# Four fused layers on eight cores: another order of the steps on every engine, keys made by POOL, and a plain f32 output projection in layer L1

### What does this kernel compute?

```python
def attention_L0_L3(x, bias, mask, ...):
    xn = layernorm(x, g_in)
    q = (xn @ Wq) * scale;  k, v = split(xn @ Wkv)      # one null key and value ahead of them
    sim = q @ k.T + bias;   sim = where(causal and mask, sim, -max)
    return layernorm((softmax(sim) @ v) @ Wo, g_out)

def attention_L1(x, mask, ...):
    xn = ln(x, g_norm)
    q, k = l2norm(q) * q_scale, l2norm(k) * k_scale
    sim = q @ k.T * 8.0 + rel_pos_bias(n, w0, b0, g0, w1, b1, g1, w2, b2)
    return ln((softmax(masked(sim)) @ v) @ Wout, g_out)

x = x + attention_L0(x);  x = x + attention_L1(x);  x = x + mixture_L2(x);  x = x + attention_L3(x)
```

### Which lines change?

The plan now has three parts for each step, and each item has its bank written in it. PE does part 0, the output projection of tile s-2, part 1, the transposes of the probabilities of tile s-1, and part 2; pr has two buffers. ACT takes the probabilities behind its first or both exponentials. The two halves of the query norms ("qs") come ahead of the transposes, and DVE's query_norms behind its sums. The keys of L1 are made by POOL in the even step, and their transpose ("kT") is the last item of the next step. The output projection in L1 is one plain f32 product of oT_plain with the raw weight: no rounding and no low parts of either. w_down lands in a buffer of its own.

```diff
+def odd_step(m):
+
+    norms = cosine(2 * m - 2)
+    return [[("xT", m, 0, 0)] + [("qs", m - 1, 0, 1)] * norms,
+            [("qs", m - 1, 1, 0)] * norms + [("kv", m, 0, 1)],
+            [("q", m, 0, 0), ("kvt", m, 0, 1)] + [("kT", m - 1, 0, 0)] * norms]
+
+
+def even_step(m):
+
+    return [[], [("q", m, 1, 0)], [("q", m, 2, 0), ("q", m, 3, 1)]]
+
+
 def schedule():
-    plan = {PRO: [("xT", 0, 0), ("kv", 0, 0), ("q", 0, 0), ("kvt", 0, 0), ("q", 0, 1), ("q", 0, 2), ("q", 0, 3)],
-            0: [("xT", 1, 0), ("kv", 1, 0), ("q", 1, 0), ("kvt", 1, 0), ("q", 1, 1), ("q", 1, 2)]}
-    for m in range(2, MOE_TILES // 2):
-        roots = [[("qs", m - 1, n)] if cosine(2 * m - 2) else [] for n in range(2)]
-        plan[2 * m - 3] = ([("xT", m, 0), ("q", m - 1, 3), ("kv", m, 0)] + roots[0]
-                           + [("q", m, 0), ("kvt", m, 0)] + roots[1])
-        plan[2 * m - 2] = [("q", m, 1)] + ([("kT", m, 0)] if cosine(2 * m) else []) + [("q", m, 2)]
-    plan[1] += [("pos", 0, 0)]
-    plan[2] = [("pos", 1, 0)] + plan[2]
-    plan[4] = [("pos", 2, 0)] + plan[4] + [("pos", 3, 0)]
-    plan[6] = [("rows", 0, 0)] + plan[6] + [("rows", 1, 0)]
-    m = MOE_TILES // 2
-    plan[2 * m - 3] = [("q", m - 1, 3), ("qs", m - 1, 0), ("qs", m - 1, 1)]
-    plan[MOE] = [("xT", m, 0), ("xT", m + 1, 0)]
-    plan[END] = [("kv", m, 0), ("q", m, 0), ("kvt", m, 0), ("q", m, 1), ("q", m, 2), ("q", m, 3)]
-    plan[2 * m] = [("kv", m + 1, 0), ("q", m + 1, 0), ("kvt", m + 1, 0), ("q", m + 1, 1), ("q", m + 1, 2)]
+    plan = {PRO: [[], [], [("xT", 0, 0, 0), ("kv", 0, 0, 1), ("q", 0, 0, 0), ("kvt", 0, 0, 1),
+                           ("q", 0, 1, 0), ("q", 0, 2, 1), ("q", 0, 3, 0)]],
+            0: [[("xT", 1, 0, 0)], [], [("kv", 1, 0, 1), ("q", 1, 0, 0), ("kvt", 1, 0, 1), ("q", 1, 1, 0), ("q", 1, 2, 1)]],
+            1: [[("xT", 2, 0, 0)], [("q", 1, 3, 1), ("kv", 2, 0, 0)], [("q", 2, 0, 0), ("kvt", 2, 0, 1)]],
+            2: even_step(2)}
+    half = MOE_TILES // 2
+    for m in range(3, half):
+        plan[2 * m - 3], plan[2 * m - 2] = odd_step(m), even_step(m)
+    for at, entry in ((1, ("pos", 0, 0, 0)), (2, ("pos", 1, 0, 0)), (4, ("pos", 2, 0, 0)), (5, ("pos", 3, 0, 0))):
+        plan[at][2].append(entry)
+    m = NT // 2 + 1
+    plan[NT - 1] = [[("rows", 0, 0, 1), ("xT", m, 0, 0), ("qs", m - 1, 0, 1)], [("qs", m - 1, 1, 0), ("kv", m, 0, 1)],
+                    [("rows", 1, 0, 0), ("q", m, 0, 1), ("kvt", m, 0, 0), ("kT", m - 1, 0, 1)]]
+    plan[MOE_TILES - 3] = [[("qs", half - 1, 0, 1)], [("qs", half - 1, 1, 0)], [("kT", half - 1, 0, 0)]]
...
-        wo_parts = split("wo", [P, NP, D])
+        wo_first_part = sb("wo_high", [P, NP, D], F32R)
+        with nc.sbuf_tensor("w_down_landing", [P, NP, D], F32) as w_down_landing:
+            pass
+        wo_parts = [wo_first_part, sb("wo_low", [P, NP, D], F32R)]
...
-            pr = attention("pr", [P, NP, 2, S])
+            pr = attention("pr", [P, 2, NP, 2, S])
             prT = attention("prT", [P, NP, P])
+            with nc.sbuf_tensor("oT_plain", [P, NP, P], F32) as oT_plain:
+                pass
...
             for k in range(KC):
                 sp.dma_start(w_gate[:, k], a["L2_cond_w_gate"][:, k * P:(k + 1) * P, :].rearrange("e p m -> p e m")
                              ).then_inc(w_gate_landed, 16)
-            for half in range(2):
-                sp.wait_ge(wo_split[half], 2)
+            sp.wait_ge(y_done, NT)
             sp.dma_start(w_down, a["L2_cond_w_down"].rearrange("e m n -> m e n")).then_inc(w_down_landed, 16)
 
...
-                        behind = MOE if s == MOE_TILES - 1 else s + 1
-                        earlier = in_bank_before(len(ALL_ITEMS) if s == LAST else items_until(behind), 1)
-                        pe.wait_ge(item_free[1], earlier)
+                        earlier = (len(ALL_ITEMS) if s == LAST else items_until(MOE) if s == MOE_TILES - 1
+                                   else items_until_transposes(s + 1))
+                        pe.wait_ge(item_free[1], in_bank_before(earlier, 1))
                         if s == MOE_TILES - 2 or s == MOE_TILES - 1:
                             pe.wait_ge(front_free, KC)
                     for n in range(half * NP // 2, (half + 1) * NP // 2):
-                        last = nc.tensor.transpose(prT_ps[:, n, :], pr[:, n].rearrange("p k j -> p (k j)"), ident[:, :])
+                        last = nc.tensor.transpose(prT_ps[:, n, :], pr[:, s % 2, n].rearrange("p k j -> p (k j)"), ident[:, :])
...
+            def wait_taken(s):
+                if cosine(s):
+                    pe.wait_ge(oT_high, 2 * s + 2)
+                else:
+                    pe.wait_ge(oT_ready, low_outs(s))
...
-                n_layer, first = s // NT, s % NT == 0
+                first = s % NT == 0
                 if s == 0:
                     pe.wait_ge(logits_ready, 1)
-                if first:
-                    pe.wait_ge(wo_high, 2 * n_layer + 2)
+                if first and cosine(s):
+                    pe.wait_ge(w_rest_landed["L1"], REST_LOADS)
+                elif first:
+                    pe.wait_ge(wo_high, 2 * ROUNDED.index(layer(s)) + 2)
                 pe.wait_ge(oT_high, 2 * s + 2)
                 if s == LAST:
                     pe.wait_ge(item_free[0], in_bank_before(len(ALL_ITEMS), 0))
                 elif s:
                     pe.wait_ge(y_taken, s)
+                if cosine(s):
+                    for n in range(NP):
+                        last = nc.tensor.matmul(y_bank(s), oT_plain[:, n, :], wo_raw["L1"][:, n, :], start=(n == 0), stop=(n == NP - 1))
+                    last.then_inc(y_done, 1)
+                    return
...
+                items(s, 0)
+                if due(s - 2, s):
+                    out_projection(s - 2)
+                items(s, 1)
                 if due(s - 1, s):
                     probs_transposed(s - 1)
-                items(s, "xT")
-                if due(s - 2, s):
-                    out_projection(s - 2)
-                items(s, "projections")
+                items(s, 2)
...
+                    nc.scalar.activation(dst, src, ACT.Copy).then_inc(free, 1)
                     if cosine(2 * m):
-                        nc.scalar.activation(sq[:, n, :], src, ACT.Square).then_inc(squared, 1)
-                    nc.scalar.activation(dst, src, ACT.Copy).then_inc(free, 1)
+                        sa.wait_ge(free, freed("q", m, n)[1])
+                        nc.scalar.activation(sq[:, n, :], dst, ACT.Square).then_inc(squared, 1)
...
+                    out = oT_plain if cosine(s) else oT[0]
+                    nc.scalar.activation(out[:, :, b * S:(b + 1) * S], pv_ps[:, b, :].rearrange("p (c i) -> p c i", c=NP),
                                          ACT.Identity, bias=W[layer(s)]["nv_col"]).then_inc(oT_high, 1)
...
             def step(s):
                 if due(s - 2, s):
                     take_out(s - 2)
+                items(s, 0)
+                if due(s - 3, s):
+                    scale_y(s - 3)
+                exponential(s, 0)
+                items(s, 1)
+                late = s % 2 and not cosine(s)
+                if not late:
+                    exponential(s, 1)
                 if due(s - 1, s):
                     take_probs(s - 1)
-                items(s, "xT")
-                if due(s - 3, s):
-                    scale_y(s - 3)
-                for k in range(2):
-                    exponential(s, k)
+                if late:
+                    exponential(s, 1)
                 if s in (1, 3):
                     pos_exponential(s // 2)
-                items(s, "projections")
+                items(s, 2)
                 for tile in x_tile_at(s):
                     normalised_x(tile, s)
-                if s in (1, NT + 1):
+                if s == 1:
                     for half in range(2):
-                        round_out(LAYERS[s // NT], half)
+                        round_out("L0", half)
                 if s == 1:
...
-                if s and k == 0:
-                    pool.wait_ge(prT_done, 2 * s)
+                if s >= 2 and k == 0:
+                    pool.wait_ge(prT_done, 2 * s - 2)
                 if s == MOE_TILES and k == 0:
                     pool.wait_ge(down_done, NG * NCH)
-                tt(pr[:, :, k, :], ex[:, k, :, 0:S], rc[:, k].unsqueeze(2).to_broadcast([P, NP, S]), ALU.mult).then_inc(pr_ready, 1)
+                tt(pr[:, s % 2, :, k, :], ex[:, k, :, 0:S], rc[:, k].unsqueeze(2).to_broadcast([P, NP, S]), ALU.mult).then_inc(pr_ready, 1)
...
+            def keys(m):
+
+                w = W["L1"]
+                if m > NT // 2:
+                    wait_freed("kT", m - 1)
+                linked(tt(ksq[:, :, :], ksb[:, :, :], krn[:, :].unsqueeze(2).to_broadcast([P, 2, DH]), ALU.mult))
+                linked(tt(ksq[:, :, :], ksq[:, :, :], w["ks"].unsqueeze(1).to_broadcast([P, 2, DH]), ALU.mult))
```

(94 more changed lines are left out.)

28 lines of the change are left out of this document (11 added, 17 removed).

### Where does the old version spend its time?

One profiled execution on the slowest core, in us unless ns is written; L12 is line 12 of the kernel. 1 busy time (PEld: TensorE's weight loads), 2 busy tenths in 40 slices (PEclk: granted clock), 3 DMA queues, 4 the chain that ended last, 5 costly groups with the idle time before them and its releaser, 6 DMA issues.

```text
span 458.8 us, 10174 instructions; the slowest of 8 cores (453.4 to 458.8 us)
## 1 busy us (share of the span) xinstructions
PE 386.5 (84%) x3994; PEld 322.3 (70%) x3994; DVE 304.3 (66%) x658; ACT 216.8 (47%) x381; POOL 198.7 (43%) x278
## 2 busy tenths in 40 slices
PE   6876798699869849857877999999999879899874
PEld 6765687487657647656666678787789768788753
DVE  1568769687796797796778655666545347677842
ACT  2546556366645735626344424324535245556431
POOL 6674834466633634446466220002300135457651
PEclk9989989899997997999787999999999979999987
DMA  7972000091000030030002041000000000000000
GB/s 157 173 212 73 4 1 1 4 188 54 0 2 2 2 93 1 1 92 1 1 1 57 36 124 40 1 0 1 1 1 1 1 1 1 1 14 25 13 24 23
DMA packets 24967, 16.46 MB, mean 36 GB/s; under 512 B 11072, under 2 KB 24152, under 8 KB 24920
## 3 DMA queue, kind: packets, MB, share of 16 engines
q1 hardware_dynamic: 24920, 15.81, 14.0%
HBM read 14.75 MB, written 1.06 MB: 34 GB/s over the span
## 4 chain that ended last, share of the span: by engine, by line
PE 33%; issue 27%; POOL 20%; DVE 14%; ACT 4%; DMA 1%; POOLq 0%; DVEq 0%; ACTq 0%
POOL ex L1404 6%; POOL pr L1412 5%; PE pt_ps L685 4%; PE y_ps L823 4%; PE sc_ps L893 4%; PE pt_ps L893 4%; PE pj_ps L685 2%; PE pv_ps L924 2%; DVE den L1758 2%; PE pt_ps L786 2%; POOL wo_low L1436 2%; POOL xy_rstd L1378 2%; PE y_ps L924 2%; DVE sc L1751 1%; PE pt_ps L619 1%
## 5 line engine op out<-in xcount | busy, mean ns | idle before, releaser
L1404 POOL TENSOR_TENSOR ex<-sc,mx 128x520 f32<-128x520 f32 x48 | 50.7, 1057 | 136.6 <-DVE mx L1753 135.0
L1113 ACT ACTIVATE ex<-ex 128x520 f32<-128x520 f32 x48 | 30.6, 638 | 67.1 <-POOL ex L1404 67.1
L1412 POOL TENSOR_TENSOR pr<-ex,rc 128x512 f32<-128x512 f32 x48 | 49.7, 1043 | 11.3 <-DVE rc L1761 11.0
L1758 DVE TENSOR_REDUCE den<-ex 128x8 f32<-128x520 f32 x48 | 32.9, 685 | 12.6 <-ACT ex L1113 12.6
L1753 DVE TENSOR_REDUCE mx<-sc 128x8 f32<-128x520 f32 x48 | 33.4, 695 | 1.7
L1651 DVE SCALAR_TENSOR_TENSOR oT_low<-pv_ps,vectors_late,oT_high 128x512 fp32r<-128x512 f32 x32 | 22.5, 746 | 17.6 <-ACT oT_high L1103 17.4
L823 PE MATMUL y_ps<-wo_high,oT_high 128*128 128x256 f32 x184 | 29.1, 303 | 3.8 <-ACT oT_high L1103 3.2
L1121 ACT ACTIVATE prT<-pt_ps 128x512 f32<-128x512 f32 x48 | 26.2, 596 | 12.9 <-PE pt_ps L786 12.7
L786 PE MATMUL pt_ps<-ident,pr 128*128 128x128 f32 x192 | 27.5, 289 | 4.9 <-POOL pr L1412 4.9
L802 PE MATMUL pv_ps<-prT,vD 64*64 64x512 f32 x192 | 31.3, 728 | 0.0
L1751 DVE TENSOR_TENSOR sc<-sc_ps,bias_late 128x512 f32<-128x512 f32 x32 | 22.0, 687 | 12.8 <-PE sc_ps L766 12.2
(11 more groups left out here) (375 smaller groups left out, 1124.7 us busy)
## 6 DMA issues: line engine op xcount, KB each, us to landing
wq_landing<-in_L_cond_Wq SPq DMA_DIRECT2D x3, 1024.0 KB, 7.9
X<-in_x SPq DMA_DIRECT2D x4, 256.0 KB, 5.8
wo_first<-in_L_cond_Wo SPq DMA_DIRECT2D x1, 1024.0 KB, 9.5
wo_landing<-in_L_cond_Wout SPq DMA_DIRECT2D x1, 1024.0 KB, 9.5
wq_landing<-in_L_cond_w_gate SPq DMA_DIRECT2D x2, 512.0 KB, 11.3
wo_landing<-in_L_cond_w_down SPq DMA_DIRECT2D x1, 1024.0 KB, 6.6
wq_landing<-in_L_cond_w_up SPq DMA_DIRECT2D x2, 512.0 KB, 4.9
wo_landing<-in_L_cond_Wo SPq DMA_DIRECT2D x1, 1024.0 KB, 7.4
```

What stands on the lines that cost most here:

```text
L1113: nc.scalar.activation(ex[:, k], ex[:, k], ACT.Exp).then_inc(exp_done, 1)
L1404: tt(ex[:, k], sc[:, k], mx[:, k].unsqueeze(2).to_broadcast([P, NP, S + 1]), ALU.subtract).then_inc(shifted, 1)
L1412: tt(pr[:, :, k, :], ex[:, k, :, 0:S], rc[:, k].unsqueeze(2).to_broadcast([P, NP, S]), ALU.mult).then_inc(pr_ready, 1)
L1758: linked(nc.vector.tensor_reduce(den[:, k], ex[:, k], AX_X, ALU.add))
```

### How long did it take before?

| what | before |
|---|---|
| median of 3 runs | 463.42 us (463.25 to 466.31) |
| the profiled execution: its own time | 460.52 us |
| the profiled execution: span of its slowest core | 458.8 us |
| PE busy | 386.5 us (84%) |
| DVE busy | 304.3 us (66%) |
| ACT busy | 216.8 us (47%) |
| POOL busy | 198.7 us (43%) |
| chain that ended last, by engine | PE 33%, issue 27%, POOL 20%, DVE 14% |

### What was expected?

The prediction took L0 and L3 to stand close to PE and L1 on hand-overs through DVE. Its terms, -9.9 - 5.5 + 4.6 - 2 = -12.8 us, gave near 450.6 us, predicted as 451 us, range 441 to 461 us.

### Did it help?

Change in run time: +1.2%.

The changed kernel is slower: 466.61 us against 462.21 us before (medians of 20 runs each), and their ratio is 1.0122, 95% interval 1.0095 to 1.0149. The profiled execution of the changed kernel took 467.70 us.

The account below looks back on a forecast made before the run.

Parts of the forecast that it names:

- L1 stands on hand-overs that go through DVE: In L1 no engine is full; two steps take 34 us, with PE busy for 25.3 and DVE for 28.2.
- Low parts of the output: In L1, taking 1.41 us of DVE out of seven tiles in the steps saves 9.9 us on the path.
- half the keys' wait: In L1, PE's 3.7 us wait per pair for DVE's keys goes, 11.1 us over three pairs; half counted, 5.5 us.
- the plain product: In L1's output projection, eight plain products take 3.44 us each against 2.87 us for three passes, costing 4.6 us.
- the later transposes and the double pr may close an eighth, 2 us: In L0 and L3, about 16 us of PE gaps in the two windows shown shrink by an eighth, saving 2 us.
- The strongest way to the other side: ACT and POOL late for PE in L0 and L3, half a microsecond in 16 steps; about 468 us, chance 0.11.
- the chain of the keys over two steps: In L1, the keys' two-step chain ends just ahead of the scores, so L1 gives back its gain.

### Why was the prediction wrong?

The main cause of the measured time: the new order of the steps makes one ACT instruction late that nothing urgent needs, the normalisation of an x tile at the end of a step, and everything behind it on ACT waits in line. Right behind it stands the copy of the attention output, for which PE now waits directly behind the scores. In steps 4, 6, 8, 10 and 18 PE stood 18.4 us ahead of the output projection, against 3.8 before (29.3 against 9.0 over all 24 projections). With nothing changed but the place of that tile, behind the copy, the changed kernel took 450.2 us: 15.4 us less, and 2.1% faster than the kernel before. The tile stood ahead of the copy in the kernel before too; what the change did was to delay it (2.97 us of waiting ahead of it in step 18, against 0.65), in L0 and L3 by ACT's second exponential, which now stands behind the copies of the probabilities, and in L1 by the query norms (3.1 us) on DVE ahead of the tile's statistics, and to leave PE nothing to do meanwhile. Giving PE its transposes back in the even steps, with ACT as in the change, left the time the same (465.9 us), so PE's order by itself is not the cause. The 15.4 us are what moving the tile is worth in the changed kernel; the same move in the kernel before was not tried.

The waits are paid a second time in the clock: on the slowest core four of those projections ran wholly or mostly at 1.2 GHz, 8.9 us more than at 2.4 GHz. But the kernel before has such stretches in other places, and its granted clock over the whole execution is no higher (0.935 to 0.949, against 0.945 to 0.963) and PE's busy time nearly the same (386.5 and 387.2 us), so it is the waits that separate the two kernels.

The balance by ratios: putting the whole order of PE, ACT and DVE back brought 20.4 us (444.4 us), so the rest of the change was worth 3.2% of 460 us, 14.8 us, of which the plain projection alone in the kernel before makes 9.1. The rest, 5.7 us if the two add up, belongs to POOL's keys, the second buffer of the probabilities and the plan; these were not taken apart. The order costs 20.4 us and the rest gains 14.8: the kernel is 5.6 us slower, which is its 1.2%. Of the order's 20.4 us, the last 5 are not explained by the tile; in the traces they go with waits of the products with the values for ACT's copies of the probabilities in steps 22 to 24 (4.8 us in the changed kernel, none before) and with a wait of 3.1 us for DVE in step 14, but no run isolates these.

Point by point:

- "L1 stands on hand-overs that go through DVE": borne out. With the plain projection put into the kernel before by itself, which takes 9.1 us of work off DVE, L1 (steps 8 to 14) fell from 108.0 to 99.4 us.
- Low parts of the output 9.9 us and half the keys' wait 5.5 us, less 4.6 us for the plain product, so L1 10.8 us faster: the mechanism was right. The keys' wait of 3.7 us a pair went. With the x tile moved behind the copy L1 takes 94.8 us, 13.2 less than before. In the changed kernel itself only 3.9 us arrived (6.5 in the median of the cores), since the waits of steps 8 and 10 took the rest.
- The plain product costs 0.57 us more than the three passes, 4.6 us over eight tiles, charged in full: the difference came out, by luck. The plain product took 3.72 us and not 3.44, and the three passes take 3.13 us from first to last record and not 2.87, which was a piece of the chain with its start under the transposes; both parts were a quarter of a microsecond short, and 3.72 - 3.13 is 0.59 us. Charging it in full was wrong: low parts and plain product together were to bring 5.3 us (9.9 - 4.6), and the plain projection by itself made the kernel 9.1 us faster, so PE does not bound L1. The Trainium skill, "FP8 and Floating Point Precision", section "TensorE Precision Notes", has true f32 as four passes through the array; here a plain product took 3.72 / 8 = 0.465 us and one fp32r pass 3.13 / 24 = 0.130 us, 3.6 times, so the trace comes near that.
- The step that failed: "the later transposes and the double pr may close an eighth, 2 us" of the gaps in L0 and L3. They opened instead: L0 took 3.8 us longer and L3 5.1 (5.2 and 5.9 in the medians of the cores). The step counted what PE would find ready sooner and did not walk ACT's new list, where the exponential, the x tile and the copy stand in a row.
- The strongest way to the other side named ACT late for PE in L0 and L3, and 468 us, near the 466.6 measured. It had a chance of 0.11, and spread the cost as half a microsecond over 16 steps, so its nearness is in part luck: most of the cost lay in five waits of 2 to 5 us, of which two stand in L1. Its other half, the chain of the keys over two steps, cost nothing: PE has no wait for the keys left.

### What carries over to other kernels?

When the order of a step is changed, write down for each engine what stands right ahead of the instruction that the bound engine waits for, and what that one waits for in turn: a cheap instruction for a later tile, waiting on a slow chain, must stand behind the urgent one and not ahead of it. Moving the waiting instruction behind the copy helped far more (15.4 us) than hastening what it waits for, ACT's second exponential (3.0 us, with 3.4 us given back in L3). And where PE waits for hand-overs, work taken off the engine that hands over can be worth dearer products on PE: the plain f32 product costs 0.6 us more of PE per tile at full clock, spares the rounding and the low parts, and made the kernel 9.1 us faster.

### What did the runs show of the hardware?

A small DVE operation was stretched beside a large one of POOL. In the kernel before, in step 9, a 128x32 operation took 2.24 us while POOL subtracted two 128x1024 operands; its neighbours of the same size took 0.18 and 0.19, the first of them also beside POOL's operation:

```profile
157.95 0.18 DVE L1673 TENSOR_SCALAR root_a<-q_sum 128x32 int32<-128x32 int32 x1
158.16 2.24 DVE L1674 TENSOR_SCALAR root_b<-root_a 128x32 int32<-128x32 int32 x1
160.44 0.19 DVE L1676 TENSOR_TENSOR root_a<-root_b 128x32 f32<-128x32 f32 x1
```

```profile
157.94 2.42 POOL L1436 TENSOR_TENSOR wo_low<-wo_landing,wo_high 128x1024 fp32r<-128x1024 f32 x1 [2.31 <-ACT wo_high L1026]
```

The DVE operation ends at 160.40, 0.04 us after POOL's. The Trainium skill, "GPSIMD Engine Reference", section "Specifications", has POOL's SBUF interfaces as shared with VectorE, with contention for DVE instructions in a 2-port mode or with two SBUF inputs. The ends that nearly meet fit such a wait, but the stretched operation has one input, no row shows in which mode it ran, and no run here isolates it. The plain projection takes this POOL operation out of L1, so a part of its 9.1 us may be this one; how much is open.
